# Two graph-attention layers on one core: ScalarE's adjacency conversions stand eight units ahead in its program instead of four

## The chip, the core and the metric

The kernel runs on one core of a Trainium2 chip. The core's engines have an instruction stream each and meet only at semaphores: TensorE (PE in the profile, its weight loads PEld), VectorE (DVE), ScalarE (ACT), GpSimd (POOL) and SyncE (SP), which here does nothing but issue transfers. The metric is the device time of one execution in microseconds (us). The kernel before took 245.96 us (median of three runs, 245.84 to 246.24).

## What is computed

Two graph layers over 4096 nodes with 128 features, each followed by a residual and a layer normalisation. `adj` is a 4096 x 4096 int32 matrix of zeros and ones, symmetric, with ones on its diagonal.

```python
x = layernorm(x + softmax(Q @ K.T + mask(adj + I)) @ V)     # layer 0: masked attention
h = x @ W.T + b_W                                            # layer 1: graph attention
e = (h @ a1)[:, None] + (h @ a2)[None, :] + b_a
e = where(e > 0, e, 0.2 * e)
att = softmax(where(adj > 0, e, -9e15), axis=1)
out = layernorm(x + att @ h)
```

With the diagonal of `adj` set, layer 0's mask leaves a row its own node alone, so the kernel does that layer as one small matrix product per node tile (a check at the end guards this, with a general path behind it that is not taken). Layer 1 is the bulk of the work: all 4096 x 4096 weights are formed and multiplied into the features.

## The kernel before

**Groups and units.** Layer 1's result is made in four groups of 1024 output nodes (G = 4). A group is summed over 16 units (U = 16), a unit being 256 input nodes, so there are 64 units, and each engine's program is written as a loop over 64 slots, one per unit (`for slot in range(S)`). The slots of different engines are not tied to each other but by semaphores.

**From adjacency to codes.** SP's `load(m)` (L540 to L550) brings 1 MB of `adj` in two transfers of 512 KB into one of eight buffers of `a_sb`; it waits until `codes(m - 8)` has emptied that buffer. ScalarE's `codes(m)` (L781, its instruction on L792) turns the int32 values into one-byte codes in `a8`. It waits for load m, and from m = 8 on for TensorE to have turned (transposed) the unit pair whose place in `a8` it overwrites. Four codes fill the part of `a8` that four units need: codes 4n and 4n+1 serve units 4n and 4n+1, codes 4n+2 and 4n+3 the other two. `a8` holds two such parts, so codes m can be written once the units up to about m - 7 are turned.

**From codes to sums.** TensorE's `turn(s)` (L1206, instruction on L1218) transposes unit s's codes into one of three PSUM banks; it waits for the codes and for the VectorE work of unit s - 3, which read that bank. VectorE's `edges(s, b)` (L968, instruction on L984) makes two blocks per unit of unnormalised attention weights in `e_sb` from the codes, a column word and the row vector `R`; in the first unit of a group it waits for that group's two halves of `R`. TensorE's `sums(s)` (L1243, instructions on L1267) adds unit s: twelve matmuls. In slot s from 10 on TensorE's program has `turn(s + 3)` and then `sums(s)`; slot 9 ends with the turns of units 11 and 12.

**The row vector.** The R of group g + 1 is made during group g. TensorE's `spread(g, h)` (L1160, instructions on L1171) spreads half h over the partitions into PSUM bank 7, in slots 11 and 13 of the group, ahead of that slot's turn and sums. ScalarE's `rows(g, h)` (L774, instruction on L779) copies the bank to `R`, in slots 12 and 14 of its own program. Both halves use bank 7, so the second spread waits for the first copy:

```python
elif g > 0:
    pe.wait_ge(r_ready, 2 * g + h)      # spread(g, h), L1166
```

**The end of a group.** ScalarE copies the group's sums out of PSUM with `copy_acc(g, h)` (L797, L801) in slot 4 of the next group; TensorE multiplies them by the weights with `project` (L1271, instructions on L1284) in slots 5 and 8; VectorE divides and adds the residual; ScalarE takes `squares` in slots 10 and 13, VectorE turns them into variances in slots 12 and 15, and GpSimd scales the rows for SP to store. The last eight units are transposed by DMA (`move`, L559), with no turn on TensorE. The first ten slots also carry layer 0 (`layer0`, `copy_xt`, `keep`, `exps`).

**ScalarE's order.** One slot of its loop issues, in this order: layer 0's copies (slots 0 to 4), one `codes(slot + 4)`, `exps` (slots 1, 2, 3, 4, 6 and 8), `rows`, `copy_acc`, `squares`. ScalarE issues in program order: what stands behind a code starts after it. In the before, slot 12 of the first group is codes 16 and then `rows(1, 0)`, slot 14 is codes 18 and `rows(1, 1)`, slot 20 is codes 24 and `copy_acc(0)`.

Of the kernel before, what the change touches and what calls it, by code (L numbers as in the profile page):

```python
# [30 lines left out]
def graph_layers(nc, x, adj, Wq, Wk, Wv, W, b, a_vec, b_a, out, force_general=False):  # L31
# [25 lines left out]
    LOADS = PARTS * CHUNKS * G  # L57
# [2 lines left out]
    NE = 8  # L60
    NM = 8
    MOVED = 8
    CODES_AHEAD = 4
    EXPS_AT = (1, 2, 3, 4, 6, 8)
    HALVED = 3
    LATE = QUADS + 1
# [21 lines left out]
    with ExitStack() as ctx:  # L88
# [172 lines left out]
        def by_dma(s):  # L261

            return s >= S - MOVED

        def turned(s):

            return min(s, S - MOVED)

        def moved(s):
            return s - (S - MOVED)  # L270

        def moved_to(eng, s):
            d = moved(s)
            eng.wait_ge(at_landed[d % NM], 16 * (d // NM + 1))

        def group_at(slot, offset):

            g, rest = divmod(slot - offset, U)
            return g - 1 if rest == 0 and 1 <= g < G else None
# [253 lines left out]
        with nc.Block() as block:  # L533
# [207 lines left out]
            def _(act):  # L741
# [6 lines left out]
                def copy_xt(i):  # L748
                    act.wait_ge(xt_ready, i + 1)
                    if i >= 4:  # L750
                        act.wait_ge(y0_ready, i - 3)
                    nc.scalar.copy(x_tr[:, i % 4, :], ps_xt[i][:, :]).then_inc(xt_copied, 1)  # L752

                def keep(i):
                    act.wait_ge(y0_ready, i + 1)
                    nc.scalar.copy(xhat_st[:, quad_tiles(i), :], ps_y0[i][:, :, 0:D + 2]).then_inc(y0_kept, 1)  # L756

                def exps(i):
                    ts = quad_tiles(i)
                    if i < 2:  # L760
                        act.wait_ge(cols_ready, i + 1)
                        act.wait_ge(bias_ready, 4)
                        exp_c, exp_r = ps_exp[i][:, 0, :], ps_exp[i][:, 1, :]
                    else:
                        wait_xhat(act, i)
                        exp_c, exp_r = cr_exp[:, 0, ts], cr_exp[:, 1, ts]
                    nc.scalar.activation(v_exp[:, ts], st_cols[:, ts, 1], ACT.Exp, bias=bias[:, 1:2],
                                         scale=1.0).then_inc(exps_ready, 1)
                    nc.scalar.activation(exp_r, st_cols[:, ts, 0], ACT.Exp, bias=bias[:, 3:4],
                                         scale=1 - SLOPE).then_inc(exps_ready, 1)  # L770
                    nc.scalar.activation(exp_c, st_cols[:, ts, 1], ACT.Exp, bias=bias[:, 0:1],
                                         scale=SLOPE - 1).then_inc(exps_ready, 1)

                def rows(g, h, src):  # L774

                    act.wait_ge(row_ready, 2 * g + h + 1)
                    if g >= 2:
                        act.wait_ge(p_ready, 2 * U * (g - 1))
                    nc.scalar.copy(R[:, g % 2, h * HW:(h + 1) * HW], src[:, :]).then_inc(r_ready, 1)  # L779

                def codes(m):  # L781

                    n, part = divmod(m, PARTS)
                    k, h = divmod(part, 2)
                    act.wait_ge(a_loaded[m % SLOTS], 32 * (m // SLOTS + 1))
                    if n >= 2:
                        pair = 4 * (n - 2) + 2 * k
                        act.wait_ge(at_ready, turned(pair + 2))
                        for u in (pair, pair + 1):
                            if by_dma(u):  # L790
                                moved_to(act, u)
                    nc.scalar.activation(a_words[:, n % 2, k, :, Q * h:Q * (h + 1), :].rearrange("p e r x -> p r e x"),  # L792
                                         a_parts[:, m % SLOTS, :, :].rearrange("p r (e x) -> p r e x", e=2),
                                         ACT.Relu, bias=code_bias[:, :], scale=CODE_SCALE,
                                         saturate=False).then_inc(codes_ready, 1)

                def copy_acc(g, h):  # L797
                    act.wait_ge(mm_done, 2 * U * (g + 1))
                    if g >= 1:
                        act.wait_ge(fin_mm, 2 * g)  # L800
                    nc.scalar.copy(acc_t[:, h * HW:(h + 1) * HW], ps_acc[g % 2][h][:, :]).then_inc(acc_copied, 1)  # L801

                def squares(g, q):
                    act.wait_ge(y_ready, 2 * g + q + 1)
                    if g >= 1:
                        act.wait_ge(frv_ready, 2 * g + q - 1)
                    for r in range(Q):
                        ins = nc.scalar.activation(junk[:, q, r, :], y[:, Q * q + r, :], ACT.Square,  # L808
                                                   accum_out=ss[:, q, r:r + 1])
                    ins.then_inc(ss_ready, 1)  # L810
# [15 lines left out]
                for slot in range(S):  # L826
                    if 4 <= slot + 4 < QUADS:
                        copy_xt(slot + 4)
                    if 3 <= slot + 3 < QUADS:
                        keep(slot + 3)  # L830
                    if slot + CODES_AHEAD < LOADS:
                        codes(slot + CODES_AHEAD)
                    if slot in EXPS_AT:
                        exps(2 + EXPS_AT.index(slot))
                    for h in range(2):
                        if slot % U == R_AT[h] and slot // U + 1 < G:
                            rows(slot // U + 1, h, ps_row)
                    if (g := group_at(slot, ACC_AT)) is not None:
                        copy_acc(g, 0)
                        copy_acc(g, 1)  # L840
                    for q in range(2):
                        if (g := group_at(slot, SQUARE_AT + NEXT_HALF * q)) is not None:
                            squares(g, q)
# [21 lines left out]
            def _(dve):  # L865
# [102 lines left out]
                def edges(s, b):  # L968

                    g, t = divmod(s, U)  # L970
                    k = 2 * s + b
                    word_codes = code_moved[moved(s) % NM] if by_dma(s) else ps_code[s % NA]
                    if b == 0:
                        if by_dma(s):
                            moved_to(dve, s)
                        else:
                            dve.wait_ge(at_ready, s + 1)
                        if t == 0:
                            dve.wait_ge(r_ready, 2 * (g + 1))
                        if g == 0 and t % 2 == 0:  # L980
                            dve.wait_ge(words_ready, t + 2)
                    if k >= NE:
                        dve.wait_ge(mm_done, k - NE + 1)
                    nc.vector.scalar_tensor_tensor(out=e_sb[:, k % NE, :], in0=R[:, g % 2, :],  # L984
                                                   scalar=cr_word[:, 0, 2 * t + b:2 * t + b + 1],
                                                   in1=word_codes[:, :, b], op0=ALU.max,
                                                   op1=ALU.mult).then_inc(p_ready, 1)
# [413 lines left out]
```

## Time and profile before

| | |
|---|---|
| time, median of three runs | 245.96 us (245.84 to 246.24) |
| the profiled execution's own time | 246.06 us |
| its span, first to last instruction | 244.3 us |
| TensorE busy | 227.7 us (93%) |
| VectorE busy | 185.9 us (76%) |
| ScalarE busy | 154.6 us (63%) |
| GpSimd busy | 63.4 us (26%) |
| mean transfer rate over the span | 302 GB/s |
| mean granted TensorE clock | 0.990 of 2.4 GHz |

The busy times overlap, and their shares are means over the whole span, in which stages differ. The profiled execution's own time is 1.76 us longer than its span.

### The profile page before, as it was taken

What the parts mean: (1) busy time and instruction counts of PE and PEld (TensorE: products, weight loads), DVE (VectorE), ACT (ScalarE), POOL (GpSimd) and SP (SyncE); (2) the same over time, 40 slices, a digit from 0 to 9 for tenths busy, and PEclk for the clock granted to TensorE, in tenths of its full rate; (3) what the DMA queues carried; (4) which work ended last, traced back from release to release, by engine and by line L of the source; (5) the groups of instructions that cost most, each with busy time, mean ns of one, the idle gap of its engine ahead of it and who ended that gap; (6) DMA issues with size and microseconds to landing.
All of it is one profiled execution on the core that took longest, in us unless ns stands there. A gap on an engine that the chain in (4) does not pass through costs nothing.

```text
span 244.3 us, 3945 instructions
## 1 busy us (share of the span) xinstructions
PE 227.7 (93%) x1445; PEld 127.0 (52%) x1445; DVE 185.9 (76%) x284; ACT 154.6 (63%) x182; POOL 63.4 (26%) x107
## 2 busy tenths in 40 slices
PE   3869999999999999999999999999999999999970
PEld 2745666455555556455555545565455555544550
DVE  1378788886998776979677787977877778899352
ACT  3287986989769977640789993710899991420041
POOL 3375578999500000003120000002300000042241
PEclk9999999999999999999999999999999999999996
DMA  5999999999999999999979999999489997310102
GB/s 149 367 383 370 385 386 387 384 386 387 384 387 386 385 387 386 385 384 386 349 167 362 387 396 395 387 386 369 137 295 343 389 256 147 66 51 15 43 3 91
DMA packets 52600, 73.85 MB, mean 302 GB/s; under 512 B 15457, under 2 KB 19810, under 8 KB 52578
## 3 DMA queue, kind: packets, MB, share of 16 engines
q1 hardware_dynamic: 52000, 73.43, 86.4%
q8 instruction: 13, 0.21, 0.3%
q10 hardware_dynamic: 578, 0.13, 0.3%
q14 instruction: 9, 0.07, 0.1%
HBM read 69.36 MB, written 2.10 MB: 293 GB/s over the span
## 4 chain that ended last, share of the span: by engine, by line
PE 85%; POOL 4%; ACT 4%; issue 2%; DMA 1%; DVE 1%; POOLq 0%; DVEq 0%; ACTq 0%
PE banks L1267 68%; PE banks L1218 9%; PE banks L1284 3%; ACT a L792 3%; PE banks L1156 2%; DMA x_sb<-in_x_dram 1%; PE banks L1171 1%; POOL f_parts L682 1%; PE banks L1142 1%; POOL feat L675 1%; POOL rstd L643 1%; POOL f_parts L680 1%; ACT xhat_st L756 0%; POOL xhat_st L648 0%; PE banks L1188 0%
## 5 line engine op out<-in xcount | busy, mean ns | idle before, releaser
L1267 PE MATMUL banks<-e_sb,f_parts 128*128 128x512 f16 (+1 forms) x786 | 183.3, 382 | 1.8 <-DVE e_sb L996 1.2
L984 DVE SCALAR_TENSOR_TENSOR e_sb<-R,cr_word,banks 128x1024 f32<-128x1024 f32 x108 | 133.5, 1275 | 23.5 <-PE banks L1218 20.6
L792 ACT ACTIVATE a<-a_sb,code_bias 128x2048 fp8e4<-128x2048 int32 x64 | 124.8, 1997 | 3.5 <-DMA a_sb<-in_adj_dram 3.0
L1267 PEld LDWEIGHTS banks<-e_sb,f_parts 128*128 128x128 f16 x786 | 72.9, 96 | 86.2 <-issue 1.7
L700 POOL TENSOR_TENSOR frstd<-frv,minus_half 128x4 f32<-128x4 f32 x7 | 8.0, 1149 | 156.5 <-DVE frv L1020 156.5
L1218 PEld LDWEIGHTS banks<-ident,a 128*128 128x128 f16 x432 | 28.2, 97 | 10.3 <-ACT a L792 0.5
L1218 PE MATMUL banks<-ident,a 128*128 128x128 f16 x432 | 32.5, 219 | 0.2 <-ACT a L792 0.2
L779 ACT COPY R<-banks 128x512 f32<-128x512 f32 x8 | 4.7, 587 | 31.7 <-PE banks L1171 31.7
L984 DVE SCALAR_TENSOR_TENSOR e_sb<-R,cr_word,x_sb 128x1024 f32<-128x1024 f32 x16 | 20.5, 1324 | 0.0
L808 ACT ACTIVATE junk<-y 128x128 f32<-128x128 f32 x28 | 8.3, 297 | 19.0 <-DVE y L1011 18.9
L1156 PE MATMUL banks<-m0c_um,x_tr 128*128 128x130 f32 x64 | 9.7, 299 | 1.4 <-ACT x_tr L752 0.7
L1156 PEld LDWEIGHTS banks<-m0c_um,x_tr 128*128 128x128 f32 x64 | 8.9, 208 | 3.0 <-issue 1.2
L752 ACT COPY x_tr<-banks 128x512 f32<-128x512 f32 x8 | 4.7, 586 | 8.0 <-PE banks L1142 8.0
L682 POOL TENSOR_TENSOR f_parts<-feat,f_parts 128x512 f16<-128x512 f32 (+1 forms) x9 | 9.5, 1054 | 0.7
L1142 PE MATMUL banks<-ident,x_sb 128*128 128x128 f32 x32 | 5.7, 310 | 4.2 <-DMA x_sb<-in_x_dram 4.2
L1002 DVE RECIPROCAL rden<-banks 128x4 f32<-128x4 f32 x7 | 1.3, 183 | 10.6 <-PE banks L1284 10.6
L1284 PEld LDWEIGHTS banks<-w2c_den,acc_t 128*128 128x128 f32 x64 | 8.3, 191 | 2.0 <-DVE acc_t L1097 1.0
L1284 PE MATMUL banks<-w2c_den,acc_t 128*128 128x129 f32 x64 | 8.7, 276 | 0.7 <-DVE acc_t L1097 0.7
L675 POOL TENSOR_TENSOR feat<-xhat_st,v_exp 128x508 f32<-128x508 f32 (+1 forms) x9 | 8.4, 938 | 2.5 <-DVE xhat_st L951 1.5
L643 POOL TENSOR_TENSOR rstd<-rv,minus_half 128x4 f32<-128x4 f32 x8 | 8.3, 1036 | 2.4 <-DVE rv L928 1.9
L847 ACT COPY acc_t<-banks 128x512 f32<-128x512 f32 x1 | 0.6, 586 | 12.7 <-PE banks L1267 12.7
L940 DVE BATCH_NORM_STATS2 bn<-xhat_st 128x6 f32<-128x128 f32 x24 | 5.2, 281 | 4.3 <-ACT xhat_st L756 4.2
(113 smaller groups left out, 108.7 us busy)
## 6 DMA issues: line engine op xcount, KB each, us to landing
a_sb<-in_adj_dram SPq DMA_DIRECT2D x128, 512.0 KB, 10.7
x_sb<-in_x_dram SPq DMA_DIRECT2D x8, 256.0 KB, 8.7
out_dram<-out_sb SPq DMA_DIRECT2D x8, 256.0 KB, 5.9
x_sb<-a SPq DMA_TRANSPOSE x8, 3.4
w_nat<-in_L_gnn_W_dram ACTq DMA_DIRECT2D x1, 64.0 KB, 2.6
wv<-in_L_gnn_Wv_dram ACTq DMA_DIRECT2D x1, 64.0 KB, 3.0
acol<-in_L_gnn_a_vec_dram SPq DMA_DIRECT2D x1, 1.0 KB, 3.1
bcol<-in_L_gnn_b_W_dram ACTq DMA_DIRECT2D x1, 0.5 KB, 2.9
```

Of the source, the lines that this page charges most:

```text
L643: nc.gpsimd.tensor_tensor(rstd[:, i % 2, :], rv[:, i % 2, :], minus_half[:, :].broadcast_to([P, Q]), ALU.pow).then_inc(rstd_ready, 1)
L675: nc.gpsimd.tensor_tensor(f[:, :, 0:D - 1], xhat[:, ts, 0:D - 1], v_exp[:, ts].unsqueeze(2).broadcast_to([P, n, D - 1]), ALU.mult).then_in ...
L682: nc.gpsimd.tensor_tensor(fl[:, ts, :], f, fh[:, ts, :], ALU.subtract).then_inc(kept, 1)
L700: nc.gpsimd.tensor_tensor(frstd[:, q, :], frv[:, Q * n:Q * (n + 1)], minus_half[:, :].broadcast_to([P, Q]), ALU.pow).then_inc(frstd_ready, 1)
L792: nc.scalar.activation(a_words[:, n % 2, k, :, Q * h:Q * (h + 1), :].rearrange("p e r x -> p r e x"), a_parts[:, m % SLOTS, :, :].rearrang ...
L808: ins = nc.scalar.activation(junk[:, q, r, :], y[:, Q * q + r, :], ACT.Square, accum_out=ss[:, q, r:r + 1])
L984: nc.vector.scalar_tensor_tensor(out=e_sb[:, k % NE, :], in0=R[:, g % 2, :], scalar=cr_word[:, 0, 2 * t + b:2 * t + b + 1], in1=word_codes ...
L1142: ins = nc.tensor.transpose(ps_xt[i][:, q * P:(q + 1) * P], x_sb[:, Q * i + q, :], ident[:, :])
L1156: ins = nc.tensor.matmul(ps_y0[i][:, q, 0:D + 2], x_tr[:, i % 4, q * P:(q + 1) * P], m0c_um[:, :], start=True, stop=True)
L1218: ins = nc.tensor.transpose(ps_at[s % NA][:, r * P:(r + 1) * P], a16[:, n % 2, c // 2, c % 2, r * P:(r + 1) * P], ident16[:, :])
L1267: ins = nc.tensor.matmul(dst, f[:, j, :], e_half[:, k % NE, cols, part], start=(opened and n == 0), stop=(j == T - 1 and n == 2))
L1284: ins = nc.tensor.matmul(ps[:, r, 0:D + 1], acc_t[:, c:c + P], w2c_den[:, :], start=True, stop=True)
```

## The change

From slot 9 on, ScalarE's program gives two codes in a slot instead of one, until it stands eight units ahead: slots 9 to 12 issue codes 13 and 14, 15 and 16, 17 and 18, 19 and 20, and every later slot issues `codes(slot + 8)`, to slot 55, which issues the last one, 63. The code's place inside a slot stays: ahead of `exps`, `rows`, `copy_acc` and `squares`. So slot 12 is now codes 19 and 20 and then `rows(1, 0)`, slot 14 codes 22 and `rows(1, 1)`, slot 20 codes 28 and `copy_acc(0)`. The number of instructions of every kind, their sizes and their waits are the same; no other engine's program is touched.

```diff
-    CODES_AHEAD = 4
+    CODES_AHEAD, CODES_LEAD, LEAD_AT = 4, 8, 9
...
+        def codes_before(slot):
+
+            return min(slot + min(CODES_AHEAD + max(slot - LEAD_AT, 0), CODES_LEAD), LOADS)
...
-                    if slot + CODES_AHEAD < LOADS:
-                        codes(slot + CODES_AHEAD)
+                    for m in range(codes_before(slot), codes_before(slot + 1)):
+                        codes(m)
                     if slot in EXPS_AT:
                         exps(2 + EXPS_AT.index(slot))
```

## Rows read from the trace of the kernel before

**Rows 1.** The page, part 4: shares by engine of the chain that ended last.
```profile
PE 85%; POOL 4%; ACT 4%; issue 2%; DMA 1%; DVE 1%; POOLq 0%; DVEq 0%; ACTq 0%
```
**Rows 2.** TensorE's groups by line, 43 to 235 us: busy, mean ns | idle before.
```profile
L1267 PE MATMUL banks<-e_sb,f_parts 128*128 128x512 f16 (+1 forms) x722 | 168.0, 382 | 0.0
L1218 PE MATMUL banks<-ident,a 128*128 128x128 f16 x394 | 29.7, 219 | 0.0
```
**Rows 3.** Stretches of 10 us: length, engines' busy us, PEclk, DMA share, GB/s.
```profile
60.00:70.00 10.00, 10.00 (x77) 5.69 (x75) 9.56 (x9) 7.15 (x5) 4.50 (x6) 1.00 1.05 386
...
160.00:170.00 10.00, 10.00 (x68) 5.42 (x67) 8.54 (x12) 0.00 (x0) 2.05 (x2) 1.00 1.05 387
...
220.00:230.00 10.00, 10.00 (x46) 4.22 (x45) 8.11 (x18) 0.00 (x0) 3.12 (x2) 1.00 0.09 30
```
**Rows 4.** The chain in order of time: start us, us, what.
```profile
113.96 0.45 PE banks L1218 x8
...
117.11 0.44 PE banks L1171 x4
...
161.25 2.71 PE banks L1267 x12
...
212.63 18.98 PE banks L1267 x90
```
**Rows 5.** Timeline of ScalarE, 54 to 100 us: start, us, instruction [idle before].
```profile
55.10 7.67 ACT L792 ACTIVATE a<-a_sb,code_bias 128x2048 fp8e4<-128x2048 int32 x4
64.42 0.59 ACT L779 COPY R<-banks 128x512 f32<-128x512 f32 x1 [1.65 <-PE banks L1171]
...
71.66 11.46 ACT L792 ACTIVATE a<-a_sb,code_bias 128x2048 fp8e4<-128x2048 int32 x6
83.03 1.05 ACT L801 COPY acc_t<-banks 128x512 f32<-128x512 f32 x2
...
86.15 2.00 ACT L792 ACTIVATE a<-a_sb,code_bias 128x2048 fp8e4<-128x2048 int32 x1 [0.17 <-DMA a_sb<-in_adj_dram]
...
91.57 2.00 ACT L792 ACTIVATE a<-a_sb,code_bias 128x2048 fp8e4<-128x2048 int32 x1 [0.71 <-DMA a_sb<-in_adj_dram]
```
**Rows 6.** Adjacency loads issued to 58.5 us, then landing of the one at 58.0.
```profile
L549 SPq DMA_DIRECT2D a_sb<-in_adj_dram x42: 602/1222/2526, 2.2 to 58.0; - x42
...
DMA to landing us min/median/max: 11.9/11.9/11.9
```
**Rows 7.** Timeline of TensorE, 69 to 98 us.
```profile
70.54 0.60 PE L1171 MATMUL banks<-ident,cr_word 128*128 128x128 f32 x4
...
80.45 0.61 PE L1218 MATMUL banks<-ident,a 128*128 128x128 f16 x8
...
96.23 1.05 PE L1284 MATMUL banks<-w2c_den,acc_t 128*128 128x129 f32 x8
```
**Rows 8.** Timeline of all engines around 25 us.
```profile
23.59 2.02 ACT L792 ACTIVATE a<-a_sb,code_bias 128x2048 fp8e4<-128x2048 int32 x1
...
25.66 0.62 PE L1218 MATMUL banks<-ident,a 128*128 128x128 f16 x8 [0.24 <-ACT a L792]
```
**Rows 9.** Timeline of VectorE, 60 to 82 us.
```profile
60.44 16.81 DVE L984 SCALAR_TENSOR_TENSOR e_sb<-R,cr_word,banks 128x1024 f32<-128x1024 f32 x14 [0.54 <-DVE w2c_den L909]
77.94 2.47 DVE L984 SCALAR_TENSOR_TENSOR e_sb<-R,cr_word,banks 128x1024 f32<-128x1024 f32 x2 [0.68 <-PE banks L1218]
```
**Rows 10.** Three stretches around TensorE's idle times, columns as in rows 3.
```profile
12.00:19.00 7.00, 4.62 (x37) 3.13 (x37) 5.06 (x18) 5.39 (x10) 5.17 (x10) 1.00 1.06 380
...
237.00:240.00 3.00, 0.06 (x1) 0.00 (x0) 2.25 (x11) 1.43 (x6) 2.18 (x4) 0.94 0.27 93
240.00:244.00 4.00, 0.19 (x2) 0.09 (x2) 0.15 (x1) 0.00 (x0) 0.00 (x0) 0.50 0.23 74
```
**Rows 11.** TensorE's waits: total us, times, longest.
```profile
PE banks L1374 <- DVE held L1119: 3.0, 1, 3.0
...
PE banks L1267 <- DVE e_sb L996: 1.2, 1, 1.2
```

## The prediction

> **What bounds the kernel now.** I read the chain of waits first. TensorE holds 85% of it, ScalarE 4% [rows 1], so a change to ScalarE's order matters only where it alters when TensorE may go on. Next, TensorE by line from 43 to 235 us: 722 summing matmuls and 394 transposes, with 0.0 us idle before either kind [rows 2]. From 43 us to the last sums TensorE is never late for anything, so nothing there can be won by handing it its codes sooner; the change starts at ScalarE's slot 9, at 55 us [rows 5].
>
> Could TensorE itself run faster beside a different neighbour? Its pace says no. Twelve matmuls take 2.71 us (226 ns each) at 161 us [rows 4], with ScalarE at 0.00 and transfers at 387 GB/s [rows 3]. At 212.63 us one entry holds 90 in 18.98 us: by the program 78 of 512 columns and 12 of 256, and 78 x 226 + 12 x 113 ns is 18.98 us, with the transfers down to 30 GB/s by 220 us. The full-rate pace is the same with and without loads.
>
> What is left is ScalarE's and the loads' timetable at the place of the change. Loads run at 386 GB/s with the transfer engines' share at 1.05 in 60 to 70 us [rows 3]: full. When ScalarE catches up with them, it takes a code every 2.71 us: code 26 at 86.15, code 28 at 91.57, each preceded by a wait for its load [rows 5].
>
> **The change part by part.** *Which code is which.* Behind `exps(7)` (slot 8) and ahead of `rows(1, 0)` (slot 12) the program before has codes 13 to 16: they are the four at 55.10. The six at 71.66 are codes 19 to 24, up to `copy_acc(0)`. Those six start 83.03 - 71.66 = 11.37 us ahead of what follows, so a code costs ScalarE 1.895 us [rows 5]. `rows(1, 0)` ran at 64.42 because there was nothing to do but wait 1.65 us for TensorE's spread. Six microseconds later, at 70.54, TensorE had `spread(1, 1)` [rows 7], which needs that copy.
>
> *What stands ahead of `rows(1, 0)` now.* Codes 13 to 20, eight instead of four. Nothing ahead of code 13 is altered, so it starts at 55.10 again. By ScalarE's own pace code 20 could start at 55.10 + 7 x 1.895 = 68.37. But it needs load 20. Two transfers make a load, so its second half is issue 42, at 58.0 us, and that one landed 11.9 us later, at 69.9 [rows 6]. Counting back from code 26's wait agrees: 86.15 - 6 x 2.71 = 69.89. This landing cannot come sooner: issue 42 needs `codes(12)`, which stands ahead of code 13 and so was over by 55.10, three microseconds before it; what paced it was the full transfer engines.
>
> The Trainium skill (DMA: Bandwidth & Descriptors, section Anatomy of one DMA — SWDGE (gpsimd) path) gives a transfer a fixed 2.0 us plus its bytes at 436 GB/s, measured on another issuing path. For 512 KB that is an estimate of 3.2 us, by which load 20 would be there at 61.2 and ScalarE's pace alone would decide; the trace does not agree, with 11.9 us in a full queue.
>
> *The sum.* Code 20 starts at 69.9 and is followed 1.9 us later by `rows(1, 0)`: 71.8. The copy takes 0.59 us [rows 5]: 72.39. From ScalarE's end to TensorE's start is 0.05 us where this hand-over is seen (23.59 + 2.02 = 25.61, then 25.66) [rows 8]: 72.44. `spread(1, 1)` started at 70.54 before. TensorE waits **1.9 us**, and since matmuls go in order, the turn of unit 16, the sums of unit 13 and all that follows wait with it. With no idle time behind it to take this up [rows 2], and a tail in which each step follows TensorE's last sums, the end moves by the same 1.9 us.
>
> Bounds: at the low end the load costs nothing, and ScalarE's pace gives 68.37 + 1.895 + 0.59 + 0.05 = 70.90, 0.36 us late. At the high end load 20 lands 0.5 us later than it did (about the spread of such landings in the same stretch; an estimate): 2.4 us. I take the measured landing.
>
> *The second copy.* `rows(1, 1)` stands behind codes 21 and 22. Load 22 comes at 86.15 - 4 x 2.71 = 75.3, so the copy ends at 75.3 + 1.9 + 0.6 = 77.8. VectorE needs it for the edges of unit 16. Before, 14 edges ran without a gap from 60.44 [rows 9], units 11 to 17 at 1.195 us each ((16.81 - 1.28) / 13, an edge alone being 1.28), so unit 16 began at 72.4. Now it begins at 77.85 and its two blocks end at 80.3. The first to need that is the turn of unit 19, whose PSUM bank unit 16 holds: at 80.45 before [rows 7], at 82.35 with the 1.9 us. It has 2.0 us to spare, and VectorE regains 0.7 us in each slot (2.4 against TensorE's 3.16, which is 2.71 of sums and 0.45 of turn [rows 4]). Cost: nothing, with the first stall as its cover; without that stall 0.1 us would be left.
>
> *`copy_acc(0)`* now stands behind code 28, whose load still comes at 91.57; code and two copies (1.05 us) end by 94.5, and `project` wants them at 96.23 [rows 7] plus 1.9. Nothing.
>
> *Later groups.* There ScalarE has caught up and is held by TensorE's turns. `rows(2, 0)` stands behind code 36, which needs unit 29's turn, over at 114.41; the code ends at 116.3, and `spread(2, 0)` runs from 117.11 to 117.55 [rows 4]. 1.2 us to spare; all these times move together, and group 3 repeats it. `squares` come some 10 us later than before and may hold VectorE a few tenths, which it has. On SP's queue a load waits only for the code eight before it, which now comes no later; the stores and the last eight DMA transposes behind the loads come as early or earlier, and TensorE never waited for those.
>
> So the profiled execution's 246.06 us becomes 248.0, and the median, 0.1 us under it, **247.9 us**.
>
> **The rivals.** *Loads early, hardly any stall.* Were loads 19 and 20 there when ScalarE gets to them, the stall would be the 0.36 us of ScalarE's own pace: 246.3 us, no measurable change (0.2%, 0.5 us, is about what can be told here). For: nothing in the change slows a load. Against: the full transfer share and the landing read twice at 69.9. It decides if load 20 lands before 68.5.
>
> *A stall that is taken up.* If somewhere behind 72 us TensorE waited for a thing fixed in time, such as a transfer, the 1.9 us would be swallowed there: 246.0. The zero idle time speaks against it.
>
> *Faster.* The loads' pauses around 120 and 170 us, in which ScalarE was held at `rows`, go, so the last codes and DMA transposes are early. If TensorE's last sums waited for those, the end would come sooner by that wait. Rows 2 and the pace at 212 us give the wait as zero: 245.9 at best.
>
> *The clock falls in the stall.* TensorE's 3.0 us wait near the end [rows 11] shows the granted clock at 0.94 in it, and 0.50 afterwards, which is 1.2 GHz; after the 1.2 us wait near 16 us it stayed at 1.00 [rows 10, 11]. A stall of 1.9 us lies between. Were the clock to fall, every microsecond at 1.2 GHz costs half of one. No row shows how soon it comes back; between nothing and a stretch as long as that 3.0 us, I take the far end, 1.5 us on top: 249.4. The Trainium skill (TensorE: Matmul & The Clock Gate, Part 1: The HAM clock gate) says that the throttled clock is the default and activity releases it; the row at 0.50 agrees. The long idle time that it took there makes this unlikely here.
>
> **How the numbers follow.** Forecast 0.80, with its own range 247.5 to 248.5 (landing 0.4 early to 0.5 late). Early loads 0.07, taken up 0.05, faster 0.02, clock 0.06. The range 246.3 to 248.9 takes in the early loads and the run-to-run spread, leaving out about 0.13. Slower 0.88: forecast, clock, and 0.02 of the early loads at their edge; same 0.10; faster 0.02.
>
> **What would show it.** In the changed profile ScalarE's timeline has code 20 starting at 69.9 behind a wait for its load, and R's copy at 71.8. TensorE's waits get a new line, the spread on L1171 behind ScalarE's R copy on L779, once, 1.9 us. R's second copy comes near 77.2, VectorE has one gap of some 5 us ahead of unit 16, and TensorE no second wait. From there every TensorE start is 1.9 us later to the end, at clock 1.00. I am wrong if that wait is missing or much shorter, if a second one follows at unit 19's turn, or if the sums keep a different pace than 2.71 us for twelve.

## The result and the profile after

The changed kernel took 247.16 us (median of 12 runs, 246.34 to 248.34) against 245.93 us (12 runs, 245.36 to 246.95). The ratio is 1.005 (95% interval 1.0033 to 1.0067), so it is slower by 0.8 to 1.6 us. The forecast was 247.9, in a range of 246.3 to 248.9; the median lies in that range, and 0.3 us below the forecast's own narrower one (247.5 to 248.5).

The profiled execution took 246.71 us, with a span of 244.9. Lines below the new helper are four further down in its listing: L1267 is L1271, L1171 is L1175, L984 is L988, L792 is L796, L779 is L783.

TensorE's waits from 43 to 231 us, where the kernel before had none [rows 2]: what waited and for whom, total us, times, longest.

```profile
PE banks L1175 <- ACT R L783: 1.3, 1, 1.3
```

One wait, of the spread for ScalarE's copy of R. ScalarE's timeline shows where the copy stands now.

```profile
55.16 11.45 ACT L796 ACTIVATE a<-a_sb,code_bias 128x2048 fp8e4<-128x2048 int32 x6
66.79 2.00 ACT L796 ACTIVATE a<-a_sb,code_bias 128x2048 fp8e4<-128x2048 int32 x1 [0.17 <-DMA a_sb<-in_adj_dram]
69.50 2.00 ACT L796 ACTIVATE a<-a_sb,code_bias 128x2048 fp8e4<-128x2048 int32 x1 [0.71 <-DMA a_sb<-in_adj_dram]
71.41 0.57 ACT L783 COPY R<-banks 128x512 f32<-128x512 f32 x1
72.23 2.00 ACT L796 ACTIVATE a<-a_sb,code_bias 128x2048 fp8e4<-128x2048 int32 x1 [0.25 <-DMA a_sb<-in_adj_dram]
...
76.83 0.57 ACT L783 COPY R<-banks 128x512 f32<-128x512 f32 x1
...
93.06 1.05 ACT L805 COPY acc_t<-banks 128x512 f32<-128x512 f32 x2
```

Eight codes run from 55.16; the last two, codes 19 and 20, each wait for a load. Code 20 starts at 69.50 and R's first copy at 71.41, seven microseconds later than before [rows 5]. Its load, the 42nd transfer, in the loads' view:

```profile
L553 SPq DMA_DIRECT2D a_sb<-in_adj_dram x1: 1229/1229/1229, 58.2 to 58.2; - x1
...
DMA to landing us min/median/max: 11.3/11.3/11.3
```

58.2 + 11.3 is 69.5, where [rows 6] gave 69.9. TensorE's timeline answers to [rows 7]:

```profile
67.91 2.87 PE L1271 MATMUL banks<-e_sb,f_parts 128*128 128x512 f16 x12
72.12 0.62 PE L1175 MATMUL banks<-ident,cr_word 128*128 128x128 f32 x4 [1.34 <-ACT R L783]
72.58 0.61 PE L1222 MATMUL banks<-ident,a 128*128 128x128 f16 x8
...
75.74 0.61 PE L1222 MATMUL banks<-ident,a 128*128 128x128 f16 x8
...
82.05 0.61 PE L1222 MATMUL banks<-ident,a 128*128 128x128 f16 x8
```

The spread starts at 72.12 instead of 70.54. Twelve sums are followed 2.71 us after their start by what comes next, so without a wait it would have been 67.91 + 2.71 = 70.62 here: a delay of 1.50 us. (The bracket says 1.34 because it counts from the modelled end of the last matmul. Below, a *wait* is the bracket's figure and a *delay* is reckoned from the start of the sums ahead of it, as here.) The chain in order of time shows the delay kept to the end, at an unchanged pace:

```profile
214.23 18.98 PE banks L1271 x90
...
234.10 2.04 PE banks L1271 x18
```

The 90 matmuls take 18.98 us as in [rows 4], 1.60 us later; 0.08 of that the execution had before the change begins. VectorE answers to [rows 9]:

```profile
60.52 12.01 DVE L988 SCALAR_TENSOR_TENSOR e_sb<-R,cr_word,banks 128x1024 f32<-128x1024 f32 x10 [0.54 <-DVE w2c_den L913]
77.49 14.39 DVE L988 SCALAR_TENSOR_TENSOR e_sb<-R,cr_word,banks 128x1024 f32<-128x1024 f32 x12 [4.96 <-issue]
```

It stood idle for 4.96 us until R's second half came (the bracket names no releaser, but the copy ended at 77.40), and caught up without TensorE waiting a second time. The granted clock through the wait, columns as in [rows 3]:

```profile
70.60:72.10 1.50, 0.18 (x1) 0.01 (x1) 1.50 (x2) 1.38 (x2) 0.00 (x0) 1.00 1.04 384
72.10:76.00 3.90, 3.88 (x29) 2.32 (x30) 0.42 (x1) 3.08 (x2) 0.00 (x0) 1.00 1.05 388
```

### The profile page after: what moved, and what is told of

Read it like the earlier page. It is cut to its first block, busy times and chain, and to the rows that moved or that the text cites. A ratio compares the mean times of both kernels' runs of the same rounds, so it can differ in the third digit from the quotient of the medians.

```text
span 244.9 us, 3945 instructions
## 1 busy us (share of the span) xinstructions
PE 229.6 (94%) x1445; PEld 128.8 (53%) x1445; DVE 185.8 (76%) x284; ACT 156.5 (64%) x182; POOL 63.4 (26%) x107
## 4 chain that ended last, share of the span: by engine, by line
PE 75%; POOL 8%; DMA 6%; ACT 5%; issue 3%; DVE 2%; SPq 0%; POOLq 0%; DVEq 0%; ACTq 0%
PE banks L1271 58%; PE banks L1222 8%; DMA a_sb<-in_adj_dram 5%; PE banks L1288 3%; ACT a L796 3%; PE banks L1160 2%; POOL xhat_st L652 2%; POOL rstd L647 2%; PE banks L1175 2%; POOL f_parts L686 1%; DMA x_sb<-in_x_dram 1%; POOL feat L679 1%; PE banks L1146 1%; POOL f_parts L684 1%; ACT R L783 1%
## 5 line engine op out<-in xcount | busy, mean ns | idle before, releaser
L1271 PE MATMUL banks<-e_sb,f_parts 128*128 128x512 f16 (+1 forms) x786 | 183.3, 382 | 1.2 <-DVE e_sb L1000 0.8
L988 DVE SCALAR_TENSOR_TENSOR e_sb<-R,cr_word,banks 128x1024 f32<-128x1024 f32 x108 | 133.2, 1275 | 24.6 <-PE banks L1222 16.7
L796 ACT ACTIVATE a<-a_sb,code_bias 128x2048 fp8e4<-128x2048 int32 x64 | 126.7, 2001 | 35.4 <-PE banks L1222 28.3
L1271 PEld LDWEIGHTS banks<-e_sb,f_parts 128*128 128x128 f16 x786 | 72.9, 96 | 85.6 <-issue 1.4
L988 DVE SCALAR_TENSOR_TENSOR e_sb<-R,cr_word,x_sb 128x1024 f32<-128x1024 f32 x16 | 20.5, 1325 | 0.0
L1160 PE MATMUL banks<-m0c_um,x_tr 128*128 128x130 f32 x64 | 10.6, 318 | 1.4 <-ACT x_tr L756 0.7
L1160 PEld LDWEIGHTS banks<-m0c_um,x_tr 128*128 128x128 f32 x64 | 9.7, 225 | 3.0 <-issue 1.2
L1146 PE MATMUL banks<-ident,x_sb 128*128 128x128 f32 x32 | 6.2, 329 | 4.1 <-DMA x_sb<-in_x_dram 4.1
L783 ACT COPY R<-banks 128x512 f32<-128x512 f32 x8 | 4.6, 580 | 7.4 <-PE banks L1175 7.4
```

The source lines that it names most:

```text
L1146: ins = nc.tensor.transpose(ps_xt[i][:, q * P:(q + 1) * P], x_sb[:, Q * i + q, :], ident[:, :])
L1160: ins = nc.tensor.matmul(ps_y0[i][:, q, 0:D + 2], x_tr[:, i % 4, q * P:(q + 1) * P], m0c_um[:, :], start=True, stop=True)
L1271: ins = nc.tensor.matmul(dst, f[:, j, :], e_half[:, k % NE, cols, part], start=(opened and n == 0), stop=(j == T - 1 and n == 2))
```

## The experiments

The theory: the change costs one wait, TensorE's second spread for R's first copy, whose length is set by the landing of load 20. The rivals: running eight codes ahead costs by itself, in each group or through the transfers; or ScalarE's order and work set the wait and the load does not. Each kernel starts from the changed one and is compared with the kernel before on the same chip.

**Lead built after R is made.**

```diff
-    CODES_AHEAD, CODES_LEAD, LEAD_AT = 4, 8, 9
+    CODES_AHEAD, CODES_LEAD, LEAD_AT = 4, 8, 15
```

> Eight codes ahead, but the lead is built in slots 15 to 18, behind both copies of R for group 1; groups 2 and 3 have it in full. Theory (the only cost is TensorE's one wait for R's first copy, which stands behind code 20 and its load): that copy is back near 64.4 us, TensorE waits for no copy of R, and the time is that of the kernel before within 0.3 us. Rival (eight ahead costs by itself, in every group or through the transfers): about 1.2 us over the kernel before, as the changed kernel.

Measured: 246.24 us, ratio 1.0002 (0.9983 to 1.002). The first copy starts at 64.53 and TensorE waits for no copy of R. Eight ahead in groups 2 and 3 costs nothing that can be measured, and gains nothing.

**R's copies ahead of the codes of their slot.**

```diff
+                    for h in range(2):
+                        if slot % U == R_AT[h] and slot // U + 1 < G:
+                            rows(slot // U + 1, h, ps_row)
                     for m in range(codes_before(slot), codes_before(slot + 1)):
                         codes(m)
...
-                    for h in range(2):
-                        if slot % U == R_AT[h] and slot // U + 1 < G:
-                            rows(slot // U + 1, h, ps_row)
```

> The change as it is, eight ahead from slot 9 on, with R's copies ahead of the codes of their slot instead of behind them, so that the first copy follows code 18. Theory: code 18's load is there by 64.4, the copy runs near 66.5, TensorE wants it at 70.6: no wait, time as before within 0.3 us. Rival (the lead itself costs): 1.2 us over before, since the codes are as early as in the change.

Measured: 245.98 us, ratio 0.9999 (0.9982 to 1.0016). In its ScalarE timeline the copy starts 4.8 us sooner than in the change:

```profile
66.63 0.56 ACT L783 COPY R<-banks 128x512 f32<-128x512 f32 x1
```

The lead is whole from slot 9 on, and the cost is gone: it hung on what stands ahead of one copy.

**Nine ahead.**

```diff
-    CODES_AHEAD, CODES_LEAD, LEAD_AT = 4, 8, 9
+    CODES_AHEAD, CODES_LEAD, LEAD_AT = 4, 9, 8
```

> Nine codes ahead, the lead begun a slot sooner, so that R's first copy stands behind code 21. Theory: one load more in front of the copy, which come 2.71 us apart: load 21 lands near 72.3, TensorE's one wait is 1.3 + 2.7 = 4.0 us, and the time is 4.0 us over the kernel before, some 2.7 over the changed kernel. Rival (a cost by the lead): a ninth code adds an eighth of 1.2, so 1.4 over before.

Measured: 252.87 us, ratio 1.0275 (1.0238 to 1.0312), 6.9 us over before instead of 4.0. The place was right, the size was not. ScalarE's code 21, TensorE's timeline and, after them, stretches of this kernel:

```profile
73.02 2.00 ACT L796 ACTIVATE a<-a_sb,code_bias 128x2048 fp8e4<-128x2048 int32 x1 [0.71 <-DMA a_sb<-in_adj_dram]
```

```profile
68.21 2.87 PE L1271 MATMUL banks<-e_sb,f_parts 128*128 128x512 f16 x12
75.64 1.09 PE L1175 MATMUL banks<-ident,cr_word 128*128 128x128 f32 x4 [4.55 <-ACT R L783]
76.52 1.06 PE L1222 MATMUL banks<-ident,a 128*128 128x128 f16 x8
77.37 4.58 PE L1271 MATMUL banks<-e_sb,f_parts 128*128 128x512 f16 x12
81.79 0.61 PE L1222 MATMUL banks<-ident,a 128*128 128x128 f16 x8
```

```profile
74.00:75.00 1.00, 0.00 (x0) 0.00 (x0) 0.00 (x0) 1.00 (x2) 0.00 (x0) 0.58 1.06 391
...
76.00:78.00 2.00, 2.00 (x14) 1.61 (x13) 0.00 (x0) 1.73 (x1) 0.00 (x0) 0.50 1.04 384
...
82.00:84.00 2.00, 2.00 (x16) 1.00 (x13) 2.00 (x3) 1.50 (x1) 0.00 (x0) 1.00 1.04 384
```

Still one wait: 75.64 - (68.21 + 2.71) is a delay of 4.7 us, longer than expected because code 21 was taken up at 73.02 and not at 72.3. In the wait the clock fell to 0.50, which is 1.2 GHz. From the spread to the turn behind the next sums took 81.79 - 75.64 = 6.15 us where the profile after has 75.74 - 72.12 = 3.62: 2.5 us more, after which the clock is back at 1.00. This is the clock rival of the prediction, priced there at 1.5 us.

**Loads made shorter.**

```diff
                     for e in range(2):
-                        sp.dma_start(a_pairs[:, m % SLOTS, e, :, :],
-                                     adj_t[:, 2 * g + h, e, :, col:col + PW]).then_inc(a_loaded[m % SLOTS], 16)
+                        w = PW // 4 if 14 <= m <= 18 and e == 1 else PW
+                        sp.dma_start(a_pairs[:, m % SLOTS, e, :, 0:w],
+                                     adj_t[:, 2 * g + h, e, :, col:col + w]).then_inc(a_loaded[m % SLOTS], 16)
```

> The change as it is, but the second transfer of loads 14 to 18 brings a quarter of its bytes, so the loads behind them come some 5 us sooner; the rest of those five blocks is left as the buffers had it, so part of the adjacency is not the reference's. Theory (the size of the wait is set by load 20's landing, with ScalarE's own pace as its floor): code 20 follows the others without a wait, the copy ends near 70.9, and TensorE waits some 0.3 us: 0.3 to 0.5 us over before. Rival (ScalarE's order and work set it, not the load): the wait stays 1.3 us and the time 1.2 us over before.

Measured: 246.49 us, ratio 1.0022 (1.0002 to 1.0043), 0.5 us over before. ScalarE's timeline, and TensorE's:

```profile
55.35 15.24 ACT L797 ACTIVATE a<-a_sb,code_bias 128x2048 fp8e4<-128x2048 int32 x8
70.50 0.56 ACT L784 COPY R<-banks 128x512 f32<-128x512 f32 x1
```

```profile
71.20 0.62 PE L1176 MATMUL banks<-ident,cr_word 128*128 128x128 f32 x4 [0.25 <-ACT R L784]
```

The eight codes run without a gap and the wait is down to 0.25 us, a delay of 0.41 (the sums ahead of it start at 68.08). This is the prediction's lower bound (0.36 us late), and the rest of the change's delay, 1.1 us, belongs to the load.

**Seven ahead.**

```diff
-    CODES_AHEAD, CODES_LEAD, LEAD_AT = 4, 8, 9
+    CODES_AHEAD, CODES_LEAD, LEAD_AT = 4, 7, 9
```

> Seven codes ahead, begun in the same slot, so that R's first copy stands behind code 19. Theory: code 19 starts near 67.0, the copy ends by 69.6, a microsecond before TensorE wants it: no wait, the time of before within 0.3 us. Rival (a cost by the lead): three quarters of the change's, 0.9 us over before.

Measured: 245.96 us, ratio 1.0007 (0.9994 to 1.0021), no wait; the copy started at 68.88. The cost begins between seven and eight; it does not grow with the lead from the start.

**The first group's lead alone.**

```diff
-            return min(slot + min(CODES_AHEAD + max(slot - LEAD_AT, 0), CODES_LEAD), LOADS)
+            ahead = min(CODES_AHEAD + max(slot - LEAD_AT, 0), CODES_LEAD)
+            return min(slot + ahead if slot <= 15 else max(slot + CODES_AHEAD, 23), LOADS)
```

> The change's first slots alone: eight ahead is built in slots 9 to 12 and kept to slot 14, then no code is issued until slot 19, when ScalarE is four ahead again, as before, to the end. Theory: the whole cost of the change, a wait of 1.3 us and 1.2 us over before. Rival (the cost is spread over the groups): a third of it, 0.4 us.

Measured: 247.88 us (median of 7 runs, 246.40 to 250.31; 247.77 without the longest), ratio 1.007 (1.0046 to 1.0093; the longest is not in it): the whole cost and, at 1.7 us by the ratio, somewhat more. Its profiled execution took 249.90 us, the second longest of the seven. TensorE, and stretches in and behind the wait:

```profile
73.27 0.62 PE L1176 MATMUL banks<-ident,cr_word 128*128 128x128 f32 x4 [2.17 <-ACT R L784]
...
74.17 4.48 PE L1272 MATMUL banks<-e_sb,f_parts 128*128 128x512 f16 x12
```

```profile
73.00:74.00 1.00, 0.73 (x9) 0.75 (x10) 0.00 (x0) 0.75 (x2) 0.00 (x0) 1.00 1.06 391
...
74.40:74.60 0.20, 0.20 (x2) 0.13 (x1) 0.00 (x0) 0.20 (x1) 0.00 (x0) 0.50 0.91 338
...
78.00:79.00 1.00, 1.00 (x12) 0.70 (x11) 0.37 (x1) 0.75 (x3) 0.00 (x0) 1.00 1.04 385
```

Code 20 started at 70.65 in this execution and the wait was 2.17 us. The clock fell here too, but not in the wait: it was at 1.00 when TensorE went on at 73.27 and at 0.50 from 74.4 us, a microsecond into the work behind the wait. Twelve sums took 4.48 us instead of 2.87.

**TensorE spreads a slot later.**

```diff
-    SPREAD_AT, R_AT = (11, 13), (12, 14)
+    SPREAD_AT, R_AT = (11, 14), (12, 14)
```

> The change as it is, but TensorE spreads the second half of R in slot 14 of a group instead of slot 13, one slot (3.16 us) later, when the first copy is over by some 1.6 us. Theory: no wait at the spread; VectorE still gets R's second half near 77.4 (behind code 22's load) and ends unit 16's edges near 79.9, 0.6 us ahead of the turn of unit 19: the time of before within 0.3 us. Rival (the stall only moves on to unit 16's edges): TensorE waits at the turn of unit 19 for up to 1 us, and the time stays 0.5 to 1 us over before.

Measured: 245.44 us, ratio 0.9988 (0.9975 to 1.0001). TensorE has no wait from 43 to 231 us, at the turn of unit 19 neither. ScalarE's copy and TensorE's spread:

```profile
70.80 0.57 ACT L783 COPY R<-banks 128x512 f32<-128x512 f32 x1
```

```profile
70.66 0.61 PE L1222 MATMUL banks<-ident,a 128*128 128x128 f16 x8
...
73.81 0.60 PE L1175 MATMUL banks<-ident,cr_word 128*128 128x128 f32 x4
```

The copy came 0.6 us sooner than in the change's profile, but still ended 0.7 us behind the 70.66 at which the spread would have stood in the change's order. The spread now runs at 73.81, and the cost is gone. The interval includes 1, so it is no measurable gain over before.

**The copy held back by other work.**

```diff
-    CODES_AHEAD, CODES_LEAD, LEAD_AT = 4, 8, 9
+    CODES_AHEAD, CODES_LEAD, LEAD_AT = 4, 6, 9
...
+                            if slot == R_AT[0]:
+                                for held, k in ((junk, 32), (out_sb, 9)):
...
+                                    nc.scalar.activation(to.bitcast(F8)[:, 0:k * P].rearrange("p (k d) -> p k d", d=P),
+                                                         ident[:, :].unsqueeze(1).broadcast_to([P, k, P]), ACT.Relu, saturate=False)
                             rows(slot // U + 1, h, ps_row)
```

> Six codes ahead instead of eight, so R's first copy stands behind code 18 (free in the runs so far), and two activations of other data (4096 and 1152 columns, 4.7 us at the codes' rate) put ahead of that one copy, which brings it to about 71.3 us, where the change has it, without any load. Theory (it is the lateness of this copy that costs, whatever makes it late): TensorE waits 1.2 us and the time is 1.2 to 2 us over before, like the change. Rival (codes and loads running early cost): no more than 0.3 us over before, since six ahead is less than the seven that were free.

Measured: 247.62 us, ratio 1.006 (1.0038 to 1.0082), 1.5 us by the ratio. ScalarE's timeline, with the two activations that replace codes 19 and 20 ahead of the copy, and TensorE's:

```profile
66.79 3.60 ACT L845 ACTIVATE junk<-ident 128x4096 fp8e4<-128x4096 f32 x1
70.29 1.15 ACT L845 ACTIVATE out_sb<-ident 128x1152 fp8e4<-128x1152 f32 x1
71.35 0.56 ACT L783 COPY R<-banks 128x512 f32<-128x512 f32 x1
```

```profile
72.05 0.62 PE L1181 MATMUL banks<-ident,cr_word 128*128 128x128 f32 x4 [1.02 <-ACT R L783]
```

A copy at 71.35 that waited for no load costs what the change costs, with a delay of 1.18 us in this profile (the sums ahead of it start at 68.16). What is paid for is the lateness of this copy, whatever makes it late.

**Held longer.** The same with `(out_sb, 24)`.

> As the run before, with the second activation at 3072 columns, 1.6 us longer: the copy at 72.9 and a wait of 2.8 us. Theory with the clock (a wait above 2 us lets the granted clock fall to 0.50, as it did at 2.2 and at 4.6 us, and the matmuls behind it then cost some 2 us more): 4.5 to 5.5 us over before, with the clock at 0.50 for some microseconds behind the wait. Rival (the clock fell there for another reason, with the loads): 2.8 us over before, clock 1.00.

Measured: 250.60 us (6 runs, 249.43 to 251.59), ratio 1.0192 (1.0151 to 1.0232), 4.7 us. The profiled execution was the fastest of them, and in it the clock did not fall:

```profile
73.50 0.62 PE L1181 MATMUL banks<-ident,cr_word 128*128 128x128 f32 x4 [2.67 <-ACT R L783]
...
74.40 2.87 PE L1277 MATMUL banks<-e_sb,f_parts 128*128 128x512 f16 x12
```

So the theory as I put it, that a wait above 2 us lets the clock fall, is wrong: at 2.67 us it stayed up in this execution, behind 2.17 us it fell in another. The five other executions lie 0.7 to 2.2 us above the profiled one. The mean granted clock of an execution was 0.983 to 0.988 in these five, 0.991 in the profiled one, and 0.990 to 0.995 in the 23 runs of the kernel before on this chip. So the clock may well be what they add, but none of them was profiled: where it fell, and that it is all they add, is not shown.

**The changed kernel twice more.**

> The changed kernel once more, nothing altered, for a second profile and more times. Theory: one wait for R's first copy, whose length follows the landing of load 20 in that execution (1.3 us at a landing of 69.5, one for one with it), the clock at 1.00 through it, and a median 1.2 us over before. Rival (part of the 1.2 us lies elsewhere): a wait much shorter than the difference of the last sums' starts.

> The changed kernel a third time, nothing altered, for its size: two sets of runs gave ratios of 1.005 and 1.0105. Theory (each execution pays its own landing of load 20, and some the clock on top): a wait of 0.8 to 2.3 us in the profile, a median 1.2 to 2.6 us over before, with single executions 4 us and more over it. Rival (the second set was off as a whole): 1.2 us within 0.3 and none above 3 us.

Measured: 247.74 us (6 runs, 247.54 to 251.0), ratio 1.0105 (1.0063 to 1.0148), and 247.65 us (12 runs, 247.06 to 250.24), ratio 1.0064 (1.0032 to 1.0096). The spread in the two profiles:

```profile
72.10 0.62 PE L1175 MATMUL banks<-ident,cr_word 128*128 128x128 f32 x4 [1.39 <-ACT R L783]
```

```profile
72.00 0.62 PE L1175 MATMUL banks<-ident,cr_word 128*128 128x128 f32 x4 [1.09 <-ACT R L783]
```

The waits were 1.4 and 1.1 us, behind code 20 at 69.48 and 69.38, with no other wait added and the clock at 1.00 from 66 to 86 us. The first of the two sets was expected at 1.2 us over before and came out at 2.1 by the medians and 2.6 by the ratio, a miss in size; the second, with 1.8 and 1.6, is inside its expected 1.2 to 2.6. Of the 30 runs of the changed kernel in three sets, two stand apart, at 250.24 and 251.0 us, and their mean granted clocks, 0.975 and 0.984, are the lowest of the 30 (the others have 0.987 to 0.995).

## Why the prediction was right, step by step

*Nothing to win.* TensorE has no idle time to give up behind 43 us: held. Every version in which TensorE does not wait (leads of seven, of eight built late, copies first, spread later) is within 0.12% of before.

*Code 20 and its load.* Forecast start 69.9, measured 69.50, 69.48 and 69.38 in three profiles of the change. The landing of one execution was carried to others, in which it came 0.4 to 0.5 us sooner. It was the largest error of the sum. The bounds of 0.4 early and 0.5 late were too narrow as well: over the runs that keep the loads and issue code 20 in that place, code 20 was taken up between 68.89 and 70.65. Short loads show that the landing sets the wait above the floor that ScalarE's pace sets.

*Copy and hand-over.* The copy was forecast at 71.8 and came at 71.41. The hand-over is 72.12 - (71.41 + 0.57) = 0.14 us, not 0.05, and 0.14 or 0.15 in every other profile with the wait. The one pair of rows that I had was of a different kind of matmul; that this is the reason is not shown.

*The delay.* Forecast 1.9 us; 1.50 in this profile, and by the same reckoning 1.55 and 1.25 in the two others. The error is the landing's 0.4 and, the other way, the hand-over's 0.09; the rest, 0.08, is that TensorE itself came to the spread that much later in this execution.

*From the delay to the time.* The chain's last full block, the 18 matmuls that start at 234.10 us here, starts at 232.50 before, at 232.61 to 232.65 in the four versions without a wait, at 234.08 and 233.98 in the change's other profiles, and at 234.03 where the copy was held back. In all these profiles, and in those of the other four runs, it starts within 0.02 us of 232.50 plus what TensorE was late before the spread (0 to 0.4), plus the delay, plus the 1.6 or 2.5 us where the clock fell: up to there nothing else in the change costs TensorE anything. From there to the execution's time takes 13.56 us before (246.06 - 232.50), 12.61 in this profile, and 12.97 to 14.01 in the others, in no order that follows the edits. So this profile's +0.65 us (246.71 against 246.06) is a delay of 1.6 less 0.95 of a tail that happened to be short, and single executions spread by about a microsecond in that tail. What varies in it is the landing of the last store. SP issues it 7.5 us behind the start of the 18 matmuls in every profile, and some 2.3 us follow its landing; in between lie 3.8 us before and 2.8 us in this profile (3.1 to 4.2 in the others). Before, and then this profile:

```profile
L557 SPq DMA_DIRECT2D out_dram<-out_sb x1: 372/372/372, 240.0 to 240.0; - x1
...
DMA to landing us min/median/max: 3.8/3.8/3.8
```

```profile
L561 SPq DMA_DIRECT2D out_dram<-out_sb x1: 372/372/372, 241.6 to 241.6; - x1
...
DMA to landing us min/median/max: 2.8/2.8/2.8
```

Why that landing varies is open. The three sets of times, 1.2, 2.6 and 1.6 us over before by their ratios, lie around the delay of some 1.5.

*The second copy.* Forecast near 77.2 us, measured 76.83, with VectorE idle 4.96 us (forecast some 5). Unit 16's edges end by 77.49 + 1.195 + 1.28 = 79.97, and the turn that needs them starts at 82.05: 2.1 us to spare against 2.0 forecast. The spread moved by a slot took the first stall away, and the second one did not appear, with 1.2 us to spare where the prediction left 0.1: unit 16's edges began at 76.87 in that run and not at 77.85.

*The rest.* `copy_acc(0)` ended at 94.1 (forecast 94.5). TensorE waited for nothing in the later groups, as forecast. One detail behind the rival of a gain was wrong: the loads' pause around 170 us went (386 GB/s from 170 to 172 us, 172 before), but the one around 120 stayed (25 GB/s from 124 to 126 us, 38 before).

*The rivals.* Early loads, a stall taken up later and a gain did not happen. The clock rival did not either in the three profiles of the change, but it is real: it showed in the runs with waits of 2.17 and 4.55 us. I gave it 0.06 and took 1.5 us for it, where the two profiles gave 1.6 (4.48 against 2.87 us for the sums) and 2.5. The two runs near 250 and 251 us, some 3 us above their medians, fit it with their low mean clocks; they have no profile, so it is not shown.

## What to carry to other kernels

An engine that issues in order makes everything behind a prefetch wait for that prefetch's data, as the copy at 71.41 waited here for code 20 and its load. Running further ahead is free until some short instruction that the critical engine needs stands behind a transfer that has not landed; compare its new start with the time its reader wants it, and count one load's spacing (2.71 us here) for every further place of lead. Where the prefetch is wanted, put the short instruction ahead of it, or ask for its result a step later: either brought the time back here. And treat a stall on the matrix engine as costing possibly more than its length: here up to 2.5 us more.

## What the runs showed of the hardware

The granted clock fell to 1.2 GHz in a wait of 4.55 us and, in another run, a microsecond after a wait of 2.17 us had ended, each time in the middle of a stream of matmuls that had had no gap for more than 25 us. It did not fall in or behind waits of 1.34 and 2.67 us. The length of the wait alone did not decide it between 2.17 and 2.67. The work behind the wait then took 2.5 and 1.6 us more before the clock was back at 1.00. The Trainium skill (TensorE: Matmul & The Clock Gate, section Why this matters for your kernels) warns that a long idle gap between bursts of matmuls brings the half clock back; the profile with the 4.55 us wait agrees.

With the transfer engines full, loads come evenly, 2.71 us a megabyte, but where the series stands differs between executions: load 20 was taken up anywhere from 68.89 us (the version with the later spread) to 70.65 (the lead in the first group alone). A wait that hangs on one landing varies with it, here by 1.8 us where the delay itself is some 1.5.
